# A graph network kernel whose messages are written back into their PSUM bank and scanned from there

## The chip, the cores and the metric

One core of one Trainium2 chip. The metric is device time in microseconds for one execution, the lower the better. Engines in the rows: PE is TensorE (PEld its weight load), DVE is VectorE, ACT is ScalarE, POOL is GpSimd, SP is the sync engine, which only issues DMAs here.

## The reference, cut to what matters

`x` has 100,000 nodes of 64 features; 25,000 edges join random pairs of them, sorted by destination in the inputs. Two residual layers run one after the other, each followed by a layer normalisation:

```python
def L1(x, edge_index, edge_feat, ...):
    row, col = edge_index
    m_input = concatenate([x[row], x[col], edge_feat])
    h = silu(m_input @ We1.T + be1)
    m_ij = silu(h @ We2.T + be2)
    agg = segment_sum(m_ij, row, num_segments=x.shape[0])
    h2 = silu(concatenate([x, agg]) @ Wn1.T + bn1)
    return h2 @ Wn2.T + bn2

x = layernorm(x + L0(x, edge_index, edge_weight, edge_weight_n2, ...))
x = layernorm(x + L1(x, edge_index, edge_attr_32, ...))
```

`L0` weighs each edge by the similarity of its two ends and sums over the edges of a node. The change lies in `L1`: `m_ij` are the messages, and `agg` sums them over the edges of one node.

## The kernel before, in words

The kernel is written with its own semaphores; each engine has a list of work of its own, and every `wait` line in the source is a wait on another engine's (or a DMA's) count. The edges are sorted by their source node first. Then:

- **First phase** (`body_a`, with the `dense_...` steps between): all nodes go through both layers as if they had no edges, in 98 chunks; and the edges, in 49 groups of 4 x 128, go through the first layer's edge part, with sums per node scattered to DRAM.
- **Second phase** (`body_b`, from about 1040 us on): the 49 groups once more, from the last to the first, for the second layer's edge part and for the final values of the nodes that have edges.

In the second phase each step `i` of the engines' loops works on several groups at once, by lag: the sums of group `i`, the hidden layer and messages of `i - 2`, the message sums and node layer of `i - 3`, the output of `i - 4`. Per step:

- GpSimd (lines 503 to 514) issues 4 gathers (L455, through `gather`) of propagated sums for group `i`, each one indirect DMA of 128 rows, and 4 scatters (L463, through `scatter_some`) of finished rows to the output, for group `i - 7`. The gathers wait for `b_v` of three groups earlier, the scatters for `b_out`. The profile shows the gathers by the tile that they fill (xg or zd).
- TensorE: transposes into p_x (L661), the first message layer into p_w (L667, L669), the node layer into p_e (L674, behind a wait for the message sum, L672), transposes of the running sums into p_s (L679), **the second message layer into p_z (L684)**, transposes of the new x into p_t (L689) and the output layer into p_o (L699).
- ScalarE: copies of flags, the silu of the first message layer (L872), of the node layer (L876), the square for the variance (L880), **the silu of the messages (L891) from p_z into the SBUF tile `mt`** (half of x1d), the square of the output (L895), and the copy of the transposed x (L899).
- VectorE: reductions for the variances (L1282 of L880's square, L1285 of L895's), a reciprocal square root in eight small steps (`rsqrt_step`) with the larger work between them, **the scan that sums messages along the edges of a node (L1294)**, run backwards over 64 x 512 elements as state = more x state + message, a second scan of the same kind over the first layer's messages in p_x (L1307), the scaling by the root (L1316), the output (L1319), and the sums of gathered rows with the stored ones (L1324, L1327; L1327 is the one that waits for the gather and releases ScalarE's L880).

The tile `more` of L1294 (the flags that say whether the next edge has the same node) is one of four SBUF tiles used in turn; the state enters through the SBUF tile `carry`.

Of the kernel before, what the change touches and what calls it, by code (L numbers as in the profile page):

```python
# [8 lines left out]
ACT = mybir.ActivationFunctionType  # L9
# [22 lines left out]
def wait(eng, sem, value):  # L32

    if isinstance(value, int) and value <= 0:
        return
    eng.wait_ge(sem, value)
    eng.nop(nofuse=True)
# [33 lines left out]
def gnn(nc, x, src, dst, edge_attr, edge_w, edge_w2, W, b, deg_coeff, coeff_param, scale_param,  # L71
        We1, be1, We2, be2, Wn1, bn1, Wn2, bn2, out):
    N, F = x.shape
# [43 lines left out]
    with ctx:  # L117
        def sb(name, shape, dt=F32):
            return ctx.enter_context(nc.sbuf_tensor(name, shape, dt))

        def ps(name):
            return ctx.enter_context(nc.psum_tensor(name, [P, 512], F32))

        def sem(name):
# [33 lines left out]
        be2_col = sb("be2_col", [F, 1])  # L158
# [28 lines left out]
                    for k in range(RING)]  # L187
# [16 lines left out]
        xt = [sb(f"xt{q}", [P, G * P]) for q in range(2)]  # L204
# [11 lines left out]
        carry = sb("carry", [F, 2])  # L216
# [11 lines left out]
        x1d = [sb(f"x1d{q}", [P, R * F]) for q in range(2)]  # L228
# [7 lines left out]
        pl = [a[:, :].rearrange("p (g f) -> p g f", g=G) for a in (xd, xdt)]  # L236
        x1e = sqd[:, :].rearrange("p (g f) -> p g f", g=G)
        ht = x1d[0][:, :]
        mt = x1d[1][0:F, :]
        mores = [x1t[0:F, :], hd[0:F, :], od[0:F, :], links[:, :]]  # L240
        efg = vd[0][:, 0:P]
        eft = vd[1][:, 0:P]
# [4 lines left out]
        p_t, p_x, p_w, p_z, p_s, p_d, p_e, p_o = (ps(n) for n in  # L247
                                                  ("p_t", "p_x", "p_w", "p_z", "p_s", "p_d", "p_e", "p_o"))
# [35 lines left out]
        def live(i):  # L284

            return not isinstance(i, int) or 0 <= i < GROUPS
# [10 lines left out]
        def back(i):  # L297

            return bass.ds(i * -G + (GROUPS - 1) * G, G)
# [32 lines left out]
        def flipped(a):  # L332

            n = a.shape[-1]
            assert a.ap[-1][0] == 1
            return bass.AP(a.tensor, a.offset + (n - 1), list(a.ap[:-1]) + [[-1, n]])
# [182 lines left out]
        def _(pe):  # L519
# [17 lines left out]
            def rows_in_psum(p, kind, n):  # L537
                mm(p[:, 0:n * F], ones_b[:, :], rows8[:, kind, 0:n, :].rearrange("a r f -> a (r f)"),
                   start=True, stop=False)
# [113 lines left out]
            def body_b(i, r, h, k):  # L653
                q = r % 2
                if live(i):
                    wait(pe, b_pl[q], (h + 1) * 16)
                    wait(pe, b_more, i + 1)
                    wait(pe, b_mores, i)
                    wait(pe, b_run, i)
                    for j in range(G):  # L660
                        last_mm = tr(p_x[:, j * P:(j + 1) * P], pl[q][:, j, :], ident[:, :])  # L661
                    last_mm.then_inc(b_pl_ps, 1)
                if live(i - 2):
                    wait(pe, b_xt, i - 2 + 1)
                    wait(pe, b_eft, i - 2 + 1)
                    wait(pe, b_h, i - 2)
                    mm(p_w[:, :], wt[:, 0, :], xt[q][:, :], start=True, stop=False)  # L667
                    for j in range(G):
                        last_mm = mm(p_w[:, j * P:(j + 1) * P], wt[:, 1 + j, :], eft, start=False, stop=j == G - 1)  # L669
                    last_mm.then_inc(b_h_ps, 1)  # L670
                if live(i - 3):
                    wait(pe, b_agg, i - 3 + 1)  # L672
                    wait(pe, b_n, i - 3)
                    mm(p_e[:, :], wt[:, 6, :], xt[1 - q][:, :], start=True, stop=True).then_inc(b_n_ps, 1)  # L674
                if live(i):
                    wait(pe, b_run, i + 1)
                    wait(pe, b_v, i)
                    for j in range(G):
                        last_mm = tr(p_s[:, j * F:(j + 1) * F], run[q][:, j * P:(j + 1) * P], ident[0:F, 0:F])  # L679
                    last_mm.then_inc(b_sum_ps, 1)  # L680
                if live(i - 2):
                    wait(pe, b_h, i - 2 + 1)
                    wait(pe, b_m, i - 2)
                    mm(p_z[:, :], wt[:, 5, :], ht, start=True, stop=True).then_inc(b_m_ps, 1)  # L684
                if live(i - 1):
                    wait(pe, b_x1, i)
                    wait(pe, b_xt, i - 1)
                    for j in range(G):
                        last_mm = tr(p_t[:, j * P:(j + 1) * P], x1e[:, j, :], ident[:, :])  # L689
                    last_mm.then_inc(b_xt_ps, 1)  # L690
                    wait(pe, b_ef, i)
                    wait(pe, b_eft, i - 1)
                    tr(p_d[:, 0:P], efg, ident[:, :]).then_inc(b_ef_ps, 1)
                if live(i - 3):
                    wait(pe, b_n, i - 3 + 1)
                    wait(pe, b_out, i - 3)
                    rows_in_psum(p_o, ROW_N2, G)
                    for j in range(G):
                        last_mm = mm(p_o[:, j * F:(j + 1) * F], xt[1 - q][:, j * P:(j + 1) * P], n2x[:, :], start=False,  # L699
                                     stop=j == G - 1)  # L700
                    last_mm.then_inc(b_o_ps, 1)
# [5 lines left out]
        def _(act):  # L707
            A = nc.scalar.activation
# [139 lines left out]
            def flags(i, q):  # L848

                if live(i):  # L850
                    wait(act, b_pl_ps, i - 1)
                    nc.scalar.copy(pl[q][:, :, F:2 * F],
                                   more_too[:, bass.ds(i * -G + GROUPS * G, G)].unsqueeze(2).to_broadcast([P, G, F]))\
                        .then_inc(b_more, 1)

            def body_b(i, r, h, k):
                q = r % 2
                if isinstance(i, int) and i == 0:
                    flags(0, 0)
                if isinstance(i, int) and i == 2:  # L860
                    act.wait_ge(od_out, 16 * CHUNKS)
                    act.wait_ge(a_run, GROUPS)
                if live(i):
                    wait(act, b_pl_ps, i + 1)
                    wait(act, b_agg, i - 3)
                    nc.scalar.copy(mores[r], p_x[F:P, :]).then_inc(b_mores, 1)
                if not isinstance(i, int) or i + 1 < GROUPS:
                    flags(i + 1, 1 - q)
                if live(i - 2):
                    wait(act, b_h_ps, i - 2 + 1)  # L870
                    wait(act, b_m_ps, i - 2)
                    A(ht, p_w[:, :], ACT.Silu, bias=be1_col[:, :]).then_inc(b_h, 1)  # L872
                if live(i - 3):
                    wait(act, b_n_ps, i - 3 + 1)
                    wait(act, b_carry, i - 3 + 1)
                    A(xt[1 - q][0:F, :], p_e[0:F, :], ACT.Silu, bias=bn1_col[0:F, :]).then_inc(b_n, 1)  # L876
                if live(i):
                    wait(act, b_v, i + 1)
                    wait(act, b_var, i)
                    A(sq[:, :, :], wh[:, :, :], ACT.Square).then_inc(b_sq, 1)  # L880
                if live(i - 1):
                    wait(act, b_ef_ps, i)
                    wait(act, b_h_ps, i - 1)
                    nc.scalar.copy(eft, p_d[:, 0:P]).then_inc(b_eft, 1)
                if live(i):
                    wait(act, b_ef_ps, i)
                    nc.scalar.copy(efg.rearrange("p (g f) -> p g f", g=G), edge[:, back(i), 0:EF]).then_inc(b_ef, 1)
                if live(i - 2):
                    wait(act, b_m_ps, i - 2 + 1)
                    wait(act, b_agg, i - 2)  # L890
                    A(mt, p_z[0:F, :], ACT.Silu, bias=be2_col[:, :]).then_inc(b_m, 1)  # L891
                if live(i - 3):
                    wait(act, b_o_ps, i - 3 + 1)
                    wait(act, b_var2, i - 3)
                    A(sqo, p_o[:, 0:G * F], ACT.Square).then_inc(b_sqo, 1)  # L895
                if live(i - 1):
                    wait(act, b_xt_ps, i)
                    wait(act, b_o_ps, i - 3 + 1)
                    nc.scalar.copy(xt[1 - q][:, :], p_t[:, :]).then_inc(b_xt, 1)  # L899
# [9 lines left out]
        def _(dve):  # L909
            V = nc.vector  # L910
            TT, TS, STT, TTS = V.tensor_tensor, V.tensor_scalar, V.scalar_tensor_tensor, V.tensor_tensor_scan
# [365 lines left out]
            def body_b(i, r, h, k):  # L1277
                q = r % 2
# [12 lines left out]
                    rsqrt_step(ch, 0, NE)  # L1291
                if live(i - 3):
                    wait(dve, b_m, i - 3 + 1)
                    TTS(flipped(xt[1 - q][0:F, :]), flipped(mores[(r + 1) % 4]), flipped(mt), carry[:, q:q + 1],  # L1294
                        ALU.mult, ALU.add).then_inc(b_agg, 1)
                if roots:
                    rsqrt_step(ch, 1, NE)
# [59 lines left out]
```

## Time and profile before

| | |
|---|---|
| time of three runs, us | 1571.92 median (1570.53 to 1573.29) |
| time of the profiled execution, us | 1570.61 |
| its span in the profile, us | 1568.8 |
| second phase, first gather to last scatter | 1043.5 to 1562.5 |
| busy, GpSimd | 1186.2 us (76%) in 1190 instructions |
| busy, VectorE | 1098.6 us (70%) |
| busy, TensorE matmuls | 1056.7 us (67%) |
| busy, ScalarE | 719.9 us (46%) |
| DMA over the span | 146.67 MB, 93 GB/s |

The span is what the profile covers; the profiled execution's own time is 1.8 us more. Busy shares are means over both phases, so each phase has to be read by itself. A row of the timeline gives the start, the duration, the engine, the line, what is written and read, and in brackets how long the engine had been idle and who released it; "issue" means that the profile shows nobody that it waited for.

### The profile page before, as it was taken

Reading aid. Unit: us, or ns where it says so; the run is one execution under the profiler, and the core shown is the slowest. Engines: PE = TensorE matmul, PEld = TensorE weight load, DVE = VectorE, ACT = ScalarE, POOL = GpSimd, SP = SyncE. Lnnn points to the kernel's source line nnn. Section 1 sums busy time; section 2 is a strip of 40 time slices with the busy share of each in tenths; the row PEclk is TensorE's granted clock in tenths of the full one; section 3 lists DMA queues with packets and bytes.
Section 4 is the critical chain, followed back from the end, with each engine's and each line's share of the span. In section 5 each row is a group of like instructions: output and inputs, shape, how many; then the busy total and the mean of one; then the engine's idle time right before and its main releaser. Section 6 shows DMA issues by size and latency. Waiting matters only on the chain. (4 is left out here: it accounts for less than half of the span.)

```text
span 1568.8 us, 30100 instructions
## 1 busy us (share of the span) xinstructions
PE 1056.7 (67%) x6217; PEld 799.9 (51%) x6217; DVE 1098.6 (70%) x3621; ACT 719.9 (46%) x1524; POOL 1186.2 (76%) x1190
## 2 busy tenths in 40 slices
PE   0114666788777878686877777727777777776772
PEld 0103445667566766575766666524445444444541
DVE  7776766788867767677777776737777766666662
ACT  2003444666555646464655555414554444444341
POOL 7777777677777777777777777757777777777776
PEclk9999999999999989898999998859999998888886
DMA  7985544333333333333333333222111111111110
GB/s 171 368 327 158 160 137 142 97 104 99 102 83 100 99 87 105 83 97 88 98 92 94 93 99 81 73 50 43 39 41 37 38 38 35 37 32 37 33 26 20
DMA packets 130382, 146.67 MB, mean 93 GB/s; under 512 B 77396, under 2 KB 80097, under 8 KB 130118
## 3 DMA queue, kind: packets, MB, share of 16 engines
q1 hardware_dynamic: 78128, 77.98, 16.6%
q0 software_dynamic: 37632, 41.31, 12.1%
q10 hardware_dynamic: 14486, 25.90, 4.4%
q8 instruction: 46, 0.75, 0.2%
q14 instruction: 90, 0.74, 0.2%
HBM read 65.11 MB, written 80.48 MB: 93 GB/s over the span
## 5 line engine op out<-in xcount | busy, mean ns | idle before, releaser
L459 POOL DMA_INDIRECT prop_sums<-sm,sum_at x196 | 200.4, 1022 | 67.7 <-issue 57.0
L455 POOL DMA_INDIRECT xg<-in_x_dram,src_at x196 | 195.1, 995 | 66.8 <-issue 57.6
L455 POOL DMA_INDIRECT y_all<-in_x_dram,dst_i x196 | 193.3, 986 | 59.6 <-issue 59.6
L455 POOL DMA_INDIRECT xg<-edge_rows,edge_at x196 | 191.2, 976 | 59.7 <-issue 59.4
L579 PE MATMUL p_t<-x1t,wt 128*128 128x512 f32 x196 | 109.6, 641 | 99.4 <-ACT x1t L769 99.4
L667 PE MATMUL p_w<-xt,wt 128*128 128x512 f32 x98 | 67.9, 782 | 101.2 <-ACT xt L899 101.2
L455 POOL DMA_INDIRECT xg<-prop_sums,dst_at x100 | 101.7, 1017 | 32.1 <-issue 31.8
L760 ACT ACTIVATE sqd<-p_e 128x512 f32<-128x512 f32 x98 | 58.5, 597 | 142.7 <-PE p_e L545 92.5
L463 POOL DMA_INDIRECT out_dram<-sm,out_at x100 | 100.6, 1006 | 30.5 <-issue 29.9
L455 POOL DMA_INDIRECT zd<-prop_sums,dst_at x96 | 100.7, 1049 | 29.3 <-issue 29.3
L545 PEld LDWEIGHTS p_e<-z_w,xdt 128*128 128x128 f32 x784 | 116.5, 213 | 5.4
L463 POOL DMA_INDIRECT out_dram<-vd,out_at x96 | 96.8, 1009 | 29.3 <-issue 28.9
L545 PE MATMUL p_e<-z_w,xdt 128*128 128x128 f32 x784 | 115.9, 296 | 0.0
L545 PEld LDWEIGHTS p_o<-n_w,hd 128*128 128x128 f32 x784 | 108.4, 200 | 4.1
L545 PE MATMUL p_o<-n_w,hd 128*128 128x128 f32 x784 | 108.5, 283 | 0.0
L776 ACT ACTIVATE hd<-p_t,bn_col 128x512 f32<-128x512 f32 x98 | 67.4, 687 | 82.7 <-PE p_t L579 82.3
L1255 DVE TENSOR_TENSOR_SCAN run<-links,run,p_x 64x512 f32<-64x512 f32 x48 | 61.0, 1271 | 61.9 <-ACT links L842 61.9
L1159 DVE TENSOR_REDUCE raw<-sqv 128x8 f32<-128x512 f32 x98 | 66.4, 677 | 44.8 <-ACT sqv L783 44.8
L880 ACT ACTIVATE sq<-wh 128x512 f32<-128x512 f32 x49 | 30.9, 630 | 136.5 <-DVE wh L1327 136.5
L579 PEld LDWEIGHTS p_t<-x1t,wt 128*128 128x128 f32 x196 | 30.1, 194 | 121.2 <-issue 121.2
L669 PEld LDWEIGHTS p_w<-vd,wt 128*128 128x128 f32 x392 | 72.2, 259 | 32.2 <-issue 32.2
L872 ACT ACTIVATE x1d<-p_w,be_col 128x512 f32<-128x512 f32 x49 | 33.7, 687 | 114.7 <-PE p_w L669 114.7
(241 smaller groups left out, 3090.7 us busy)
## 6 DMA issues: line engine op xcount, KB each, us to landing
prop_sums<-y_all SPq DMA_DIRECT2D x49, 512.0 KB, 6.1
xd<-in_x_dram SPq DMA_DIRECT2D x98, 256.0 KB
out_dram<-od ACTq DMA_DIRECT2D x98, 256.0 KB
edge_rows<-y_all SPq DMA_DIRECT2D x14, 686.0 KB, 4.3
prop_sorted<-sm SPq DMA_DIRECT2D x49, 128.0 KB
xd<-prop_sorted SPq DMA_DIRECT2D x25, 128.0 KB, 2.2
y_all<-in_x_dram,dst_i POOLq DMA_INDIRECT x196, 3.8
xg<-in_x_dram,src_at POOLq DMA_INDIRECT x196
```

What stands on the lines that cost most here:

```text
L455: nc.gpsimd.indirect_dma_start(to, None, table, bass.IndirectOffsetOnAxis(ap=index, axis=0))\
L459: nc.gpsimd.indirect_dma_start(table, bass.IndirectOffsetOnAxis(ap=index, axis=0), of, None)\
L463: nc.gpsimd.indirect_dma_start(table, bass.IndirectOffsetOnAxis(ap=index, axis=0), of, None, bounds_check=N - 1, oob_is_err=False).then_in ...
L545: last_mm = mm(p[:, s], left[:, s], right, start=False, stop=k == 3)
L579: mm(p_t[:, :], wt[:, 7, :], x1t[:, :], start=True, stop=True).then_inc(hd_ps, 1)
L667: mm(p_w[:, :], wt[:, 0, :], xt[q][:, :], start=True, stop=False)
L669: last_mm = mm(p_w[:, j * P:(j + 1) * P], wt[:, 1 + j, :], eft, start=False, stop=j == G - 1)
L760: A(sqd[:, :], p_e[:, :], ACT.Square).then_inc(sqd_set, 1)
L776: A(hd[:, :], p_t[:, :], ACT.Silu, bias=bn1_col[:, :]).then_inc(hd_set, 1)
L872: A(ht, p_w[:, :], ACT.Silu, bias=be1_col[:, :]).then_inc(b_h, 1)
L1159: V.tensor_reduce(raw[:, V2], r8(sqv), AXX, ALU.add).then_inc(var2_set, 1)
L1255: TTS(run[1 - q][:, :], links[:, :], p_x[0:F, :], 0.0 if isinstance(i, int) and i == 1 else run[q][:, G * P - 1:G * P], ALU.mult, ALU.add)\
```

## The change

The silu of the messages writes its result into the PSUM bank that it reads, and the message scan reads it there. The SBUF tile `mt` goes. TensorE's next matmul into that bank waits for the message sum (`b_agg`) of the group before instead of its silu (`b_m`), and ScalarE no longer waits for `b_agg` ahead of the silu.

```diff
@@ -236,7 +236,6 @@
         ht = x1d[0][:, :]
-        mt = x1d[1][0:F, :]
@@ -680,7 +679,7 @@
                 if live(i - 2):
                     wait(pe, b_h, i - 2 + 1)
-                    wait(pe, b_m, i - 2)
+                    wait(pe, b_agg, i - 2)
                     mm(p_z[:, :], wt[:, 5, :], ht, start=True, stop=True).then_inc(b_m_ps, 1)
@@ -887,8 +886,7 @@
                 if live(i - 2):
                     wait(act, b_m_ps, i - 2 + 1)
-                    wait(act, b_agg, i - 2)
-                    A(mt, p_z[0:F, :], ACT.Silu, bias=be2_col[:, :]).then_inc(b_m, 1)
+                    A(p_z[0:F, :], p_z[0:F, :], ACT.Silu, bias=be2_col[:, :]).then_inc(b_m, 1)
@@ -1291,7 +1289,7 @@
                 if live(i - 3):
                     wait(dve, b_m, i - 3 + 1)
-                    TTS(flipped(xt[1 - q][0:F, :]), flipped(mores[(r + 1) % 4]), flipped(mt), carry[:, q:q + 1],
+                    TTS(flipped(xt[1 - q][0:F, :]), flipped(mores[(r + 1) % 4]), flipped(p_z[0:F, :]), carry[:, q:q + 1],
                         ALU.mult, ALU.add).then_inc(b_agg, 1)
```

## Rows read from the trace of the kernel before

**Rows 1.** Busy time by stretch: whole phase, 16 rounds, 23 steps, one step.

```profile
core 0: us, PE busy (x) PEld busy (x) DVE busy (x) ACT busy (x) POOL busy (x), PEclk, DMA share, GB/s
1043.52:1562.52 519.00, 361.65 (x1752) 232.59 (x1752) 339.09 (x907) 223.13 (x488) 399.84 (x392) 0.87 0.15 35
1094.71:1260.81 166.10, 126.65 (x658) 82.06 (x657) 124.05 (x331) 82.12 (x181) 127.09 (x128) 0.94 0.16 39
1272.89:1522.12 249.23, 179.86 (x828) 115.81 (x827) 159.22 (x414) 104.82 (x230) 193.15 (x184) 0.84 0.15 34
1338.60:1348.90 10.30, 6.89 (x29) 4.21 (x30) 7.16 (x18) 4.56 (x10) 7.85 (x8) 0.83 0.17 37
```

**Rows 2.** Timeline of one locked step (start us, duration us, engine, line).

```profile
1367.61 0.94 POOL L455 DMA_INDIRECT zd<-prop_sums,dst_at  x1 [0.30 <-issue]
...
1370.17 0.46 DVE L1327 TENSOR_TENSOR wh<-zd,y_all 128x256 f32<-128x256 f32 x1 [1.74 <-DMA zd<-prop_sums,dst_at]
...
1371.66 0.68 ACT L891 ACTIVATE x1d<-p_z,be_col 64x512 f32<-64x512 f32 x1
...
1372.25 0.37 ACT L895 ACTIVATE sqv<-p_o 128x256 f32<-128x256 f32 x1
...
1372.71 0.42 DVE L1285 TENSOR_REDUCE raw<-sqv 128x4 f32<-128x256 f32 x1 [0.52 <-ACT sqv L895]
...
1373.62 1.28 DVE L1294 TENSOR_TENSOR_SCAN xt<-x1t,carry,x1d 64x512 f32<-64x512 f32 x1
...
1374.06 1.65 POOL L455 DMA_INDIRECT zd<-prop_sums,dst_at  x1 [0.30 <-issue]
...
1375.59 1.27 DVE L1307 TENSOR_TENSOR_SCAN run<-links,run,p_x 64x512 f32<-64x512 f32 x1
1376.01 0.97 POOL L455 DMA_INDIRECT zd<-prop_sums,dst_at  x1 [0.30 <-issue]
...
1377.93 0.69 DVE L1316 TENSOR_TENSOR sqd<-wh,ry 128x512 f32<-128x512 f32 x1 [0.17 <-DVE ry L1121]
...
1378.27 1.12 PE L684 MATMUL p_z<-x1d,wt 128*128 128x512 f32 x2
1378.53 0.94 POOL L455 DMA_INDIRECT zd<-prop_sums,dst_at  x1 [0.30 <-issue]
```

**Rows 3.** Timeline of a step whose first gather is not stretched.

```profile
1342.44 1.35 DVE L1294 TENSOR_TENSOR_SCAN xt<-hd,carry,x1d 64x512 f32<-64x512 f32 x1
1342.54 0.99 POOL L455 DMA_INDIRECT xg<-prop_sums,dst_at  x1 [0.30 <-issue]
...
1346.37 0.94 POOL L455 DMA_INDIRECT xg<-prop_sums,dst_at  x1 [0.31 <-issue]
```

**Rows 4.** Timeline: other stretched transfers, two of them with their VectorE neighbour.

```profile
1055.96 0.69 DVE L1316 TENSOR_TENSOR sqd<-wh,ry 128x512 f32<-128x512 f32 x1
1056.07 1.41 POOL L455 DMA_INDIRECT zd<-prop_sums,dst_at  x1 [0.30 <-issue]
...
1067.77 1.46 POOL L455 DMA_INDIRECT xg<-prop_sums,dst_at  x1 [0.30 <-issue]
...
1272.89 0.43 DVE L1327 TENSOR_TENSOR wh<-xg,y_all 128x256 f32<-128x256 f32 x1 [0.41 <-DMA xg<-prop_sums,dst_at]
1272.95 1.25 POOL L463 DMA_INDIRECT out_dram<-vd,out_at  x1 [0.30 <-issue]
```

**Rows 5.** Timeline: an early and the last L1327, and a scatter of the tail.

```profile
1072.64 0.41 DVE L1327 TENSOR_TENSOR wh<-zd,y_all 128x256 f32<-128x256 f32 x1
...
1522.12 0.42 DVE L1327 TENSOR_TENSOR wh<-xg,y_all 128x256 f32<-128x256 f32 x1 [0.88 <-DMA xg<-prop_sums,dst_at]
...
1543.52 0.98 POOL L463 DMA_INDIRECT out_dram<-sm,out_at  x1 [0.30 <-DVE vd L1319]
```

**Rows 6.** ScalarE groups by line: busy us, mean ns, idle before, releaser.

```profile
L880 ACT ACTIVATE sq<-wh 128x512 f32<-128x512 f32 x49 | 30.9, 630 | 136.5 <-DVE wh L1327 136.5
L826 ACT ACTIVATE sq<-p_w 128x512 f32<-128x512 f32 x49 | 29.3, 597 | 22.3 <-PE p_w L623 21.0 <-issue 1.3
```

## The prediction

> **What bounds the kernel now.** I read the grouped stretches first. Over the second phase GpSimd is busy 399.8 of 519.0 us in 392 instructions [rows 1]. The 119.2 us left are 0.304 us for each, and that is the 0.30 us that every one of its rows shows ahead of it, put down to issue [rows 2, 3]. So GpSimd waits for nobody in this phase; it issues one indirect transfer after another (4 gathers and 4 scatters a group). VectorE is busy 339.1, TensorE 361.7, ScalarE 223.1 [rows 1]. The phase can become shorter only if GpSimd's rows become shorter.
>
> Then the timeline of one step. VectorE waits 1.74 us at L1327 for the gather, so it has slack and is locked to GpSimd's rhythm [rows 2]. The first gather of the next group takes 1.65 us where others take 0.94 to 0.99 [rows 2, 3]. It starts 0.44 us after the message scan L1294 has started, and ends 0.81 us after the scan's end at 1374.90. A gather that started 0.10 us after such a scan's start took 0.99, and there the scan took 1.35 instead of 1.28 [rows 3]. Other rows stretch likewise: 1.41 for a gather that starts 0.11 us into L1316, 1.25 for a scatter that starts 0.06 us into L1327 [rows 4]. All three VectorE instructions read two SBUF tensors. The other scan, L1307, has the same form and size (64x512, one tensor each in SBUF and PSUM) and takes 1.27 against 1.28; the gather that starts 0.42 us into it takes 0.97 [rows 2]. I went through all GpSimd starts inside L1307: 47, and none is stretched. Reading: **while VectorE runs an instruction with two SBUF tensors, a GpSimd transfer that starts then waits for its end, and a PSUM operand lifts this.** The Trainium skill says so too (SBUF — State Buffer, "Who interferes with whom": with two SBUF inputs VectorE contends with a GpSimd instruction that reads SBUF).
>
> The same section infers that such an instruction leaves the generation of DMA descriptors alone (rival B). The 1.65 us row speaks against it.
>
> **The change, part by part.**
> Scan L1294 from PSUM: its own duration by L1307 1.27 for 1.28, nothing. What it gives is GpSimd's stretches.
> (a) Locked steps, from L1327 at 1272.89 to that at 1522.12: 23 steps, GpSimd busy 193.15. A step in which nothing is stretched has 7.85 us for its 8 transfers [rows 1]. 193.15 - 23 x 7.85 = 12.6. Two scatters stretched by L1327 (0.25 each, one of them in rows 4) stay: **12.1 us** saved.
> (b) Opening: the gather at 1067.77 took 1.46 instead of 0.94 [rows 4], beside L1294: **0.5**.
> (c) Between them VectorE is behind and runs at its own pace. 16 rounds of GpSimd took 127.09, 16 x 7.85 = 125.6, so 1.5 us are stretches of about 0.1 [rows 1]. They arise since a VectorE step (9.08 us, below) is a little over seven issues of GpSimd, so that GpSimd's starts drift until they meet a blocking instruction's tail. With L1294 gone they drift on to L1316's tail (which already costs some of them about 0.07). I take a quarter, **0.4**; ends 0 and 1.5.
> (d) The tail after the last gather: its last results come from VectorE just in time (the scatter at 1543.52 is released by L1319 [rows 5]), so GpSimd's stretches there (0.4 in all) are counted at 0; ends 0 and 0.4.
>
> Silu L891 into PSUM: 0.68 us now [rows 2]. No row shows an activation that writes PSUM. Nearest: a Square of 128x512 into the same SBUF tile takes 0.630 from SBUF and 0.597 from PSUM [rows 6], so one side moved to PSUM is worth 0.03. I take -0.03; ends -0.07 (twice that) and +0.68 (reading and writing one bank take turns, the silu doubles). It matters at one place: ScalarE does the square L895 right behind it, and VectorE waits 0.52 us for that ahead of L1285 [rows 2]; any change x of the silu moves VectorE's step by x. Cover: the 1.74 us wait at L1327. The Trainium skill (ScalarE: Activation LUTs, "Step-by-step: what each stage is for") calls PSUM the lower-latency destination; no row here shows it.
>
> Waits: ScalarE's wait for the message sum goes. TensorE's wait ahead of L684 changes from the silu to the message sum of the group before; TensorE has waited for that same value at L672 in the same step, so nothing new is queued behind it. The bank p_z is held until the scan ends (1374.90) instead of until the silu ends; the next matmul into it starts at 1378.27 [rows 2], 3.4 us later. All 0. If the message sum came over 3.4 us later, TensorE would wait there and L689 and L699 behind it.
>
> **What may give it back.** With the first gather unstretched the fourth comes earlier and could meet L1316. From rows 2: the fourth gather ends at 1368.55, the next first starts at 1374.06, 5.51 later; unstretched, the fourth starts 3.83 after the first (1342.54 to 1346.37 [rows 3]). 1374.06 + 3.83 = 1377.89; L1316 starts at 1377.93. So GpSimd starts 0.04 us first, and goes unstretched; with the silu at -0.03 still by 0.01. Thin. In the pair of rows 3 VectorE started 0.10 us first and GpSimd was still unstretched; in rows 4 a lead of 0.11 and one of 0.06 gave the stretch. VectorE's start relative to the gather's landing varies, in a few steps by +0.2 to +0.4, which is the safe side.
>
> **Sum.** 12.1 + 0.5 + 0.4 = 13.0. The profiled execution took 1570.61 (span 1568.8): 1557.6. That execution lies 1.3 below the median of the three runs, 1571.92; a run of the changed kernel may lie as much above.
>
> **Rivals.**
> A, L1316 takes L1294's place. If VectorE gains a few hundredths more, L1316 starts first and the fourth gather takes 1.41 instead of 0.94 in every locked step: 23 x 0.47 = 10.8 given back, **1568.4**. For: the margin above. Against: the gather's landing and L1316 move together, and delays go the safe way. It needs the lead to hold in all steps; in a quarter of them it is 1560. By the same section of the Trainium skill (whichever starts first gets the port) this is what would happen. 12%.
> B, the change does not do what it says: the stretch comes from something that both scans' starts share, not from the second SBUF tensor. Time **1570.6**. Against: the 47 unstretched starts. 7%. The Trainium skill's inference named above would come out at this time too, for another reason: nothing to gain.
> C, slower: ScalarE reading and writing one PSUM bank in one instruction. VectorE left alone steps in 9.08: (1272.89 - 0.41 of wait - 1072.64)/22 [rows 4, 5]. It would then reach the last L1327 at 1272.48 + 23 x 9.08 = 1481.3, against 1522.12 now: 40.8 us of room over 45 steps, 0.91 a step. After the change the room is 27.8, 0.62. So a doubled silu (+0.68) costs 45 x 0.06 = 3 and leaves 1560; from +0.91 (a silu of 1.6 us) it is slower than before; a silu of three times the length (+1.36) gives 45 x (1.36 - 0.91) = 20 more, **1591**. Nothing in the rows speaks for it. 4%.
> D, some mixture (L1316 in some steps, new phases between the two engines): 1559 to 1566. 9%.
> The forecast: 68%.
>
> **How the numbers follow.** 0.2% is 3.1 us, about what a measurement of this kernel can tell from no change. Faster by more: forecast, D and a little of A, 0.80. Within: most of A, B, 0.16. Slower: C, 0.04. The range reaches from 1555.0 (all of (c) and (d) saved: 1556.1, and 1 us for what the two engines' new phases may give besides) to 1568.5 (A); B, C and spread between runs stay out.
>
> **What the profile would show.** Right: the first gathers of locked steps at 0.99; GpSimd busy about 387 in 392 transfers; its idle time still 0.30 each; L1294 at 1.27; L1316 starting within 0.1 us after a gather; VectorE's wait at L1327 shorter, some 1.1. Wrong: gathers at 1.4 beside L1316 (A); at 1.65 beside L1294 (B); L891 over 1.3 and no wait for the gather at L1327 (C).

## The result and the profile after

The changed kernel takes 1557.54 us (median of four runs, 1555.96 to 1559.39) against 1572.06 (four runs, 1570.53 to 1573.29) for the kernel before: ratio 0.9909, 95% interval 0.9891 to 0.9926. It is faster by 0.9%, and the median is where the prediction put it (1557.6). How much of that agreement is earned, the row durations tell. A row of GpSimd that takes longer than its usual 0.94 to 1.02 us is called stretched, and what it takes beyond that is its stretch. The locked steps are those in which VectorE waits for a gather and so follows GpSimd's rhythm; the lock is where they begin. Steps are numbered from 0 to 48.

The view of busy time by window of the changed kernel: from its first gather of the second phase to the end of its last scatter, then the same divided at the 26th L1325 (L1327 before), and from there to the last one.

```profile
core 0: us, PE busy (x) PEld busy (x) DVE busy (x) ACT busy (x) POOL busy (x), PEclk, DMA share, GB/s
1044.64:1551.30 506.66, 363.20 (x1752) 236.55 (x1752) 338.93 (x907) 222.91 (x488) 387.58 (x392) 0.86 0.16 36
1044.64:1273.84 229.20, 166.68 (x856) 108.12 (x856) 164.50 (x440) 109.38 (x240) 175.46 (x177) 0.91 0.17 39
1273.84:1511.01 237.17, 180.30 (x834) 118.39 (x832) 159.52 (x415) 104.72 (x230) 181.03 (x184) 0.84 0.16 36
```

The phase is 12.3 us shorter (506.66 for 519.00), and GpSimd's busy time is 12.3 us shorter too (387.58 for 399.84 [rows 1]), in the same 392 transfers. The other engines do what they did: VectorE 338.9 for 339.1, ScalarE 222.9 for 223.1. The 23 locked steps hold 12.1 of it: 237.17 for 249.23 long, 181.03 for 193.15 busy.

The timeline of one locked step of the changed kernel, to be laid beside [rows 2] (the lines are up to two lower):

```profile
1367.36 0.45 DVE L1325 TENSOR_TENSOR wh<-zd,y_all 128x256 f32<-128x256 f32 x1 [1.11 <-DMA zd<-prop_sums,dst_at]
...
1368.83 0.65 ACT L889 ACTIVATE p_z<-p_z,be_col 64x512 f32<-64x512 f32 x1
1369.41 0.37 ACT L893 ACTIVATE sqv<-p_o 128x256 f32<-128x256 f32 x1
...
1370.79 1.27 DVE L1292 TENSOR_TENSOR_SCAN xt<-x1t,carry,p_z 64x512 f32<-64x512 f32 x1
1371.23 0.99 POOL L454 DMA_INDIRECT zd<-prop_sums,dst_at  x1 [0.30 <-issue]
...
1375.05 0.94 POOL L454 DMA_INDIRECT zd<-prop_sums,dst_at  x1 [0.30 <-issue]
1375.09 0.69 DVE L1314 TENSOR_TENSOR sqd<-wh,ry 128x512 f32<-128x512 f32 x1 [0.17 <-DVE ry L1119]
```

The first gather still starts 0.44 us into the message scan, and now takes 0.99 instead of 1.65. The fourth gather starts 0.04 us ahead of the scaling L1314 and takes 0.94: the thin margin of the prediction (0.04 without the silu's gain, 0.01 with it). VectorE waits 1.11 for the gather instead of 1.74.

Most of what is left of stretches in the changed kernel sits where VectorE still runs behind GpSimd. One instance, from the timeline:

```profile
1244.82 0.69 DVE L1314 TENSOR_TENSOR sqd<-wh,ry 128x512 f32<-128x512 f32 x1 [0.17 <-DVE ry L1119]
1245.27 1.09 POOL L462 DMA_INDIRECT out_dram<-vd,out_at  x1 [0.30 <-issue]
```

Before the 26th L1325 there are some 18 of them beside L1314, 3.1 us together. In the kernel before it was some 18 beside the message scan (2.4 us) and 4 beside L1316 (0.7), also 3.1.

### The profile page after: what moved, and what is told of

Its sections match the earlier page's. It is cut to its first block and busy times, and to the rows that moved or that the text cites. A ratio compares the mean times of both kernels' runs of the same rounds, so it can differ in the third digit from the quotient of the medians.

```text
span 1557.5 us, 30052 instructions
## 1 busy us (share of the span) xinstructions
PE 1060.8 (68%) x6217; PEld 805.9 (52%) x6217; DVE 1099.4 (71%) x3621; ACT 719.8 (46%) x1524; POOL 1173.6 (75%) x1190
## 5 line engine op out<-in xcount | busy, mean ns | idle before, releaser
L454 POOL DMA_INDIRECT xg<-prop_sums,dst_at x100 | 96.4, 964 | 32.1 <-issue 31.8
L454 POOL DMA_INDIRECT zd<-prop_sums,dst_at x96 | 93.8, 977 | 29.3 <-issue 29.3
L668 PEld LDWEIGHTS p_w<-vd,wt 128*128 128x128 f32 x392 | 76.5, 273 | 34.3 <-issue 34.3
```

The lines of the kernel that those rows point to most:

```text
L454: nc.gpsimd.indirect_dma_start(to, None, table, bass.IndirectOffsetOnAxis(ap=index, axis=0))\
```

## The experiments

The time of a run also moves with the first phase, which the change doesn't touch: in the 13 profiles of this study the first gather of the second phase lies anywhere between 1041.3 and 1046.6 us. So the table gives, beside the times, the length of the second phase (first gather to the end of the last scatter) and GpSimd's busy time in it, each from one profiled execution. Where a kernel was profiled twice or should not differ, these lengths agree within 0.8 us (506.66, 505.90 and 506.58; 519.00 and 519.02).

| kernel | time, us (median) | ratio to before, 95% | phase, us | GpSimd busy, us |
|---|---|---|---|---|
| before | 1572.06 | | 519.00 | 399.84 |
| changed | 1557.54 | 0.9909 (0.9891 to 0.9926) | 506.66 | 387.58 |
| changed, again | 1559.44 | 0.9914 (0.9896 to 0.9932) | 505.90 | 386.81 |
| silu in PSUM, scan from SBUF | 1571.56 | 0.9992 (0.9983 to 1.0002) | 519.02 | 399.84 |
| silu in SBUF, scan from PSUM | 1558.51 | 0.9903 (0.9888 to 0.9917) | 506.58 | 387.40 |
| before, square ahead of silu | 1566.28 | 0.9957 (0.9944 to 0.9970) | 513.47 | 394.37 |
| changed, square ahead of silu | 1561.86 | 0.9920 (0.9907 to 0.9933) | 509.02 | 389.96 |
| the same and a small copy on VectorE | 1562.99 | 0.9946 (0.9931 to 0.9961) | 510.87 | 391.68 |
| changed, lead on purpose | 1560.63 | 0.9927 (0.9903 to 0.9950) | 509.90 | 390.74 |
| changed, one extra silu | 1560.02 | 0.9934 (0.9916 to 0.9953) | 507.46 | 388.39 |
| changed, two extra silus | 1584.32 | 1.0082 (1.0063 to 1.0101) | 533.40 | 383.59 |
| before, other scan from SBUF | 1613.35 | 1.0276 (1.0252 to 1.0301) | 558.18 | 439.10 |
| changed, roots in PSUM | 1555.19 | 0.9897 (0.9878 to 0.9917) | 503.64 | 384.48 |

The kernel before was run beside each; its medians were 1573.5 (the first four experiments below: both halves, both swaps), 1570.07 (small copy, extra silus, other scan) and 1572.6 (lead on purpose, roots in PSUM, changed again). The ratios can be compared across the groups, the medians only within one.

### The two halves of the change

```diff
 silu in PSUM, scan from SBUF (against the changed kernel)
+        mt = x1d[1][0:F, :]
-                    TTS(..., flipped(mores[(r + 1) % 4]), flipped(p_z[0:F, :]), carry[:, q:q + 1],
+                    TTS(..., flipped(mores[(r + 1) % 4]), flipped(mt), carry[:, q:q + 1],
```

> The change's first half alone: the silu writes into the PSUM bank, with the changed waits, but the message scan reads the old SBUF tile, so the messages are left out of the sums (the tile holds finite values of the first phase). Theory 1 (the scan's second SBUF input makes GpSimd's transfers wait): the time is that of the kernel before, about 1572, ratio 0.998 to 1.002; first gathers of locked steps at about 1.65 us, GpSimd's busy time in the second phase about 399; the silu at 0.646 as in the changed kernel. Theory 2 (the gain comes from the silu's place, its 0.036 us or the waits): about 1558, ratio 0.991.

```diff
 silu in SBUF, scan from PSUM (against the changed kernel)
+        mt = x1d[1][0:F, :]
-                    A(p_z[0:F, :], p_z[0:F, :], ACT.Silu, bias=be2_col[:, :]).then_inc(b_m, 1)
+                    A(mt, p_z[0:F, :], ACT.Silu, bias=be2_col[:, :]).then_inc(b_m, 1)
```

> The other half alone: the silu writes the SBUF tile as before, the scan reads the PSUM bank, so it sums what the matmul left there, without the silu (the silu is left out of the messages, though it is still computed). Theory 1: all of the gain, about 1557 to 1559, ratio 0.989 to 0.993; first gathers at 0.99 us, GpSimd busy about 387. Theory 2: about 1572.

The first half alone gives nothing, 0.9992, the second all, 0.9903. Timeline of the first half, silu in PSUM and scan from SBUF:

```profile
1373.28 1.27 DVE L1293 TENSOR_TENSOR_SCAN xt<-x1t,carry,x1d 64x512 f32<-64x512 f32 x1
1373.71 1.65 POOL L455 DMA_INDIRECT zd<-prop_sums,dst_at  x1 [0.30 <-issue]
```

Timeline of the second half, silu in SBUF and scan from PSUM:

```profile
1370.36 1.27 DVE L1293 TENSOR_TENSOR_SCAN xt<-x1t,carry,p_z 64x512 f32<-64x512 f32 x1
1370.79 0.99 POOL L455 DMA_INDIRECT zd<-prop_sums,dst_at  x1 [0.30 <-issue]
```

Same engines, same lead of the scan (0.43 us in both), same scan duration; only the place of the scan's second tensor differs, and with it 1.65 or 0.99. The first half has the changed waits and the silu's new place (it takes 0.646 instead of 0.682 there, too) and keeps the old time, so these are worth nothing.

### The scan's start moved: the square ahead of the silu

```diff
 before, square ahead of silu (the same in the changed kernel)
+                if live(i - 3):
+                    wait(act, b_o_ps, i - 3 + 1)
+                    wait(act, b_var2, i - 3)
+                    A(sqo, p_o[:, 0:G * F], ACT.Square).then_inc(b_sqo, 1)
                 if live(i - 2):
                     ...
                     A(mt, p_z[0:F, :], ACT.Silu, bias=be2_col[:, :]).then_inc(b_m, 1)
-                if live(i - 3):
-                    wait(act, b_o_ps, i - 3 + 1)
-                    wait(act, b_var2, i - 3)
-                    A(sqo, p_o[:, 0:G * F], ACT.Square).then_inc(b_sqo, 1)
```

> The kernel before with ScalarE's square of the output (L895) put ahead of the silu of the messages (L891); the result stays the reference's. Theory 1 says that only a GpSimd transfer that starts while the scan runs is stretched, and only to the scan's end. VectorE no longer waits for the silu's 0.58 us, so the scan starts about 1.0 us before the first gather instead of 0.42 and ends about 0.27 after its start: a stretch of about 0.1 instead of 0.67 in some 17 to 23 locked steps, so 10 to 12 us less: about 1561, ratio 0.992 to 0.995. A rival that the scan's two SBUF inputs slow GpSimd wherever they lie in the step: about 1572.

> The changed kernel with the same swap on ScalarE. Theory 1: nothing more to gain, since GpSimd is the bound: the scaling L1316 (L1314 there) moves to about 0.55 us before the fourth gather and ends 0.14 after its start, too early to stretch it by more than 0.05: 1556 to 1559, ratio 0.989 to 0.993. Rival, that VectorE's and ScalarE's chain still sets part of the time: 45 steps by 0.5 us shorter would show as more than 5 us less, under 1552.

Timeline of the kernel before with the swap:

```profile
1343.86 1.28 DVE L1294 TENSOR_TENSOR_SCAN xt<-hd,carry,x1d 64x512 f32<-64x512 f32 x1
1344.84 1.10 POOL L455 DMA_INDIRECT xg<-prop_sums,dst_at  x1 [0.30 <-issue]
```

The scan leads by 0.98 instead of 0.44, and the gather takes 1.10 instead of 1.65. With no work and no buffer changed the second phase is 5.5 us shorter (513.47 for 519.00). Less than the 10 to 12 expected: in the locked steps the stretches beside the scan fell from 12.4 to 4.0 us as expected, but VectorE's step is shorter by half a microsecond, so ahead of the lock its scan met GpSimd's starts at other places, where 9 stretches cost 5.6 us (two of them 1 us each) instead of 2.4.

In the changed kernel the same swap costs: phase 509.02 for 506.66, 2.4 us, three times what two profiles of one kernel differ by; in the times it is not settled, since the ratio 0.9920 lies above 0.9909 but the intervals overlap. I had expected no difference. The timeline of one step shows who came in:

```profile
1344.43 0.69 DVE L1314 TENSOR_TENSOR sqd<-wh,ry 128x512 f32<-128x512 f32 x1 [0.17 <-DVE ry L1119]
1344.75 1.19 POOL L454 DMA_INDIRECT xg<-prop_sums,dst_at  x1 [0.30 <-issue]
```

The scaling leads the fourth gather by 0.32 here (by 0.30 to 0.52 in most steps, not the 0.55 worked out) and stretches it to 1.19; 24 such rows in the locked steps cost 3.7 us. That is rival A, in its mild form. That a faster VectorE saves no time also fits a phase whose end VectorE's chain does not set.

### Rival A on purpose

```diff
 the same and a small copy on VectorE (against the changed kernel with the swap)
-B_STEPS = 36
+B_STEPS = 40
+                if roots:
+                    ch.mark(V.tensor_copy(sc1[:, :], n2[:, :, 0]))
                 if live(i - 3):
                     wait(dve, b_m, i - 3 + 1)
```

> The changed kernel with the swap on ScalarE and, ahead of VectorE's message scan, one small extra copy (128x4) that moves what follows by about 0.25 us. In the run with the swap alone the scaling L1314 leads the fourth gather by 0.3 to 0.5 us and stretches it by 0.05 to 0.25. Theory 1: the lead becomes 0.05 to 0.25, the fourth gather takes 1.25 to 1.45 in nearly every locked step, 20 to 27 of them at 0.4, so GpSimd is busy 6 to 9 us more than the 389.6 of the swap alone, and the time is about 1567, ratio 0.994 to 0.998: the rival of the prediction, made on purpose, gives most of the gain back though VectorE's work grew by only 49 small copies that have slack. If phases don't matter: as the swap alone, 1561, ratio 0.992.

The edit did not do what it was made for: it moved the scan by only 0.05 us, since the copy fell into the idle time between VectorE's small instructions. The leads were 0.2 to 0.5, and the 27 stretches of the locked steps 0.05 to 0.35, 4.8 us together; the phase is 1.9 us longer than with the swap alone.

```diff
 changed, lead on purpose (against the changed kernel with the swap)
                     wait(act, b_var2, i - 3)
+                    nc.scalar.copy(msgl[:, :, :].rearrange("p g f -> p (g f)")[:, 0:360],
+                                   wt[:, :, :].rearrange("p k f -> p (k f)")[:, 0:360])
                     A(sqo, p_o[:, 0:G * F], ACT.Square).then_inc(b_sqo, 1)
```

> The rival of the prediction made on purpose, by another way than the copy on VectorE, which moved the scan by only 0.05 us: the changed kernel with the swap, and a copy of 128x360 ahead of ScalarE's square of the output, so that VectorE starts its scaling about 0.1 to 0.15 us ahead of the fourth gather instead of 0.04 behind. Theory 1: that gather takes 1.35 to 1.45 in most locked steps, 20 to 23 of them at 0.4 to 0.47: 8 to 11 us of the gain given back, 1565 to 1569, ratio 0.995 to 0.999. If the lead doesn't matter: as the changed kernel, ratio 0.991.

Timeline of a step in which the lead is there (0.046 us, unrounded):

```profile
1405.41 0.69 DVE L1315 TENSOR_TENSOR sqd<-wh,ry 128x512 f32<-128x512 f32 x1 [0.17 <-DVE ry L1120]
1405.45 1.47 POOL L454 DMA_INDIRECT zd<-prop_sums,dst_at  x1 [0.30 <-issue]
```

With so small a lead the fourth gather takes 1.47. In the changed kernel it is 0.04 us the other way and the gather takes 0.94. The price per step is as the rival had it, 0.5 us. The total is not: 3.2 us of phase given back instead of 8 to 11 (4.0 against the changed kernel of the same group, 505.90). VectorE's steps were slower and uneven in this kernel, so it caught up with GpSimd only at step 35, and of the steps after that 9 had the lead (4.2 us).

### How much room ScalarE and VectorE have

```diff
 changed, one extra silu (two: another one like it, into msgl)
                     wait(act, b_m_ps, i - 2 + 1)
+                    A(mt, p_z[0:F, :], ACT.Silu, bias=be2_col[:, :])
                     A(p_z[0:F, :], p_z[0:F, :], ACT.Silu, bias=be2_col[:, :]).then_inc(b_m, 1)
```

> The changed kernel with a second silu of the same bank into spare SBUF ahead of the real one: ScalarE and so VectorE 0.58 us longer a step. By the prediction's room (0.62 us a step until VectorE's chain sets the end) nothing is lost but for new phases: 1556 to 1561, ratio 0.989 to 0.993. If VectorE's chain were the bound: 45 x 0.58 = 26 more, 1583.

> The changed kernel with two such extra silus, 1.16 us longer a step. By the same room the chain of VectorE and ScalarE sets the end: 45 x 1.16 - 27.8 = 24 more than the changed kernel, about 1582, ratio 1.005; VectorE hardly ever waits for a gather. If there is more room than worked out: under 1575.

With one extra silu the phase is 0.8 us longer (507.46 for 506.66). VectorE catches up with GpSimd's gathers only in step 46, where it was step 25 before and about 26 in the changed kernel: the room of 0.62 us a step is nearly used up and not exceeded. With two, the time is 1584.32, 26.8 more than the changed kernel where 24 was worked out. What waits for whom has turned round (the view of waits, second phase, two extra silus):

```profile
DVE raw L1286 <- ACT sqv L896: 87.8, 49, 4.9
ACT sq L880 <- DVE wh L1328: 79.3, 49, 10.8
POOL out_dram L463 <- DVE vd L1320: 16.2, 4, 6.4
POOL out_dram L463 <- DVE sm L1320: 14.1, 4, 5.3
DVE wh L1328 <- DMA xg<-prop_sums,dst_at: 8.0, 1, 8.0
```

VectorE waits for a gather once, for the first; GpSimd, which waited for nobody, waits for VectorE's outputs. And GpSimd's busy time is the lowest of all, 383.59: fewer stretches, yet a slower kernel, since GpSimd is no longer the bound.

### The other scan into SBUF

```diff
 before, other scan from SBUF
-                    TTS(flipped(run[q][:, :]), flipped(mores[r]), flipped(p_x[0:F, :]),
+                    TTS(flipped(run[q][:, :]), flipped(mores[r]), flipped(msgl[0:F, :, :].rearrange("p g f -> p (g f)")),
```

> The kernel before, with the other scan (L1307, over the first layer's messages) reading a stale SBUF tile instead of the PSUM bank, so those sums are left out of the result; sizes and waits are the same. Theory 1 (a second SBUF input is what counts): GpSimd's second gather starts 0.42 us into that scan and is stretched from 0.97 to about 1.65 in the 17 or more locked steps: 12 to 16 us more, 1584 to 1589, ratio 1.007 to 1.011. Rival (it is something of L1294 alone): 1573, ratio 1.000.

The mechanism is as told: with its second tensor in SBUF this scan, which never stretched a transfer, now does. In the timeline two gathers in a row are stretched, one by each scan.

```profile
1300.68 1.27 DVE L1294 TENSOR_TENSOR_SCAN xt<-links,carry,x1d 64x512 f32<-64x512 f32 x1
1301.11 1.65 POOL L455 DMA_INDIRECT zd<-prop_sums,dst_at  x1 [0.30 <-issue]
...
1302.65 1.28 DVE L1307 TENSOR_TENSOR_SCAN run<-od,run,msgl 64x512 f32<-64x512 f32 x1
1303.06 1.64 POOL L455 DMA_INDIRECT zd<-prop_sums,dst_at  x1 [0.30 <-issue]
```

The size was missed by far: 39 us more in the phase and 43 in the median against the kernel before of the same group, not 12 to 16. GpSimd's busy time grew by the same 39.3 (439.10 for 399.84). Stretches beside L1307 cost 29.7 us over 47 transfers, not 17 of them; and since GpSimd was slower, VectorE caught up with it at step 17 instead of 25, so more steps were locked, and the stretches beside L1294 grew from 15.2 to 23.1 us.

### The scaling with a PSUM operand as well

```diff
 changed, roots in PSUM
-B_STEPS = 36
+B_STEPS = 40
+        root_ps = p_d[:, 2 * P:2 * P + 2 * G]
                     ch.need(ch.root)
+                    ch.need(ch.mark(V.tensor_copy(root_ps, ry[:, 0:2 * G])))
-                    TT(halves(x1e), halves(wh[:, :, :]), bc(ry[:, 0:2 * G], F), ALU.mult).then_inc(b_x1, 1)
+                    TT(halves(x1e), halves(wh[:, :, :]), bc(root_ps, F), ALU.mult).then_inc(b_x1, 1)
```

> The changed kernel, and the scaling L1314 too gets one PSUM operand: VectorE copies the 8 columns of roots that it needs into unused columns of the bank p_d (128x8, one more small instruction in the chain of a step, some 0.3 us, which has 0.62 us of room) and the scaling reads them there. Theory 1: the 18 + 2 stretches beside L1314 (3.1 and 0.6 us of GpSimd in the changed kernel) go. But what made most of them is the drift of the two engines' rhythms, which may find the next blocking instruction, L1325: 3.7 us less if it doesn't, nothing if it does. I expect 1 to 3.5 us less than the changed kernel in the same job, GpSimd busy 384 to 387. Rival: the longer VectorE chain costs more than it gives: slower than the changed kernel by 1 us or more.

> The changed kernel once more, as the mark for the other two on this chip: ratio 0.989 to 0.993, GpSimd busy 387 in the second phase.

```profile
1041.74:1545.38 503.64, 348.06 (x1752) 222.41 (x1752) 346.63 (x959) 222.98 (x488) 384.48 (x392) 0.90 0.16 36
```

This row of its view of busy time by window shows the phase at 503.64, 2.3 less than in the changed kernel of the same group (505.90) and 3.0 less than in its first profile, with 52 more VectorE instructions, which take 7.7 us more than in that profile (346.63 for 338.93). No transfer is stretched beside the scaling; 9 are beside L1328, the last large instruction with two SBUF tensors, 1.5 us together. So part of the drift did find the next blocker. By the times it is 1555.19 against 1559.44; the ratios to before, 0.9897 (0.9878 to 0.9917) and 0.9914 (0.9896 to 0.9932), overlap. The phase is shorter in the one profile; whether the times are shorter is not settled.

## Why the prediction was right, point by point

- **The bound and the mechanism.** Shown: half of the change alone gives all or nothing by the place of the scan's second tensor, and the opposite exchange on the other scan costs 39 us of phase. Why a PSUM operand lifts the wait, in the sense of what the two engines share, no run here shows.
- **(a) Locked steps, 12.1.** Measured 12.1 (193.15 to 181.03 busy, 249.23 to 237.17 long).
- **(b) Opening, 0.5, and (c) the steps in which VectorE is behind, 0.4.** This is the part of the sum that failed: the time from the first gather to the 26th L1327 became 0.2 shorter (229.20 for 229.37), not 0.9. The stretches in it did not go, they moved from the message scan to the scaling: 3.1 us before and after. The argument of (c), that GpSimd's starts drift on to the scaling, was right and its quarter too generous; (b) was wrongly taken for a case of its own: the gather of [rows 4] that lost 0.5 us beside the scan is followed, in the changed kernel, by one at 1072.6 that loses 0.3 beside the scaling.
- **(d) The tail at nothing.** 40.40 us before from the last L1327 to the end of the phase, 40.29 after: right.
- **The silu at -0.03.** It takes 0.646 instead of 0.682, -0.036; reading and writing one bank in one instruction costs nothing that these rows show.
- **The margin.** The fourth gather started 0.03 to 0.08 us ahead of the scaling in 13 of the 23 locked steps and 0.22 to 0.53 ahead in eight, and was unstretched in all 21; in two (steps 25 and 29) the scaling led by 0.28 to 0.29 and the gather took 1.22 and 1.23, 0.6 us together, for which the sum had no term. The margin was less thin than the prediction had it: a scaling that starts first by up to 0.042 us does not stretch the gather either (last section), so there were about 0.08 us to lose, not 0.04.
- **The sum.** The profile says 12.3 where the prediction said 13.0. That the median of the runs came within 0.1 of the forecast is luck: the changed kernel's profiled execution took 1559.39, 11.2 less than the one of before, since its second phase began 1.1 us later; the medians differ by 14.5, 2.2 more than the phase gives. Where the runs without a profile lost or gained the rest isn't recorded; in the profiles what varies is the first phase.
- **Rivals.** A exists, at the price per step that was given, but the time given back depends on how many steps are locked and on the lead in each, which its 23 x 0.47 took as fixed; in the kernels that made it happen it was 2 to 4 us. B and C did not come. C's room held: 0.62 us a step was worked out, an extra 0.58 cost 0.8 us of phase and an extra 1.16 cost 26.7, where 24 was worked out.

## What to carry to other kernels

Where GpSimd issues indirect DMAs back to back and its idle time is all "issue", look at the durations of single rows, not at waits: a row that takes 1.65 where its neighbours take 0.97 is waiting, and the first suspect is the instruction that runs beside it on VectorE and reads two SBUF tensors. Giving such an instruction one operand in PSUM removed the wait here, and moving its start made it smaller; then look in the timeline for the next instruction with two SBUF tensors that GpSimd's starts will meet, because two engines with different rhythms drift until they find it. And once GpSimd is freed, the gain ends where the other engine's own chain takes over: work that room out before spending it.

This kernel has more of it. In the first phase GpSimd issues 784 transfers, busy for 780.0 of the 1033.7 us that they span in the kernel before, and waits over 0.35 us for anybody only five times (16.6 us). There two scalings of 128x512 read two SBUF tensors each, L1134 and L1140. Timeline:

```profile
502.15 0.68 DVE L1140 TENSOR_TENSOR od<-vd,ry 128x512 f32<-128x512 f32 x1
502.27 1.42 POOL L455 DMA_INDIRECT xg<-edge_rows,edge_at  x1 [0.31 <-issue]
```

75 transfers beside these two take over 1.03 us, 23.5 us beyond 0.98 each, about twice what the change gained. No run tried to remove them, so what it would be worth is open. Two SBUF tensors are also not the only suspect: during the kernel's setup a transfer that started 0.65 us into a cast with one SBUF input took 1.56.

```profile
126.93 1.39 DVE L1060 CAST rows<-left 1x2048 bf16<-1x2048 f32 x1
127.58 1.56 POOL L455 DMA_INDIRECT y_all<-in_x_dram,dst_i  x1 [0.30 <-issue]
```


## What the runs showed of the hardware that was not expected

- Who waits is decided within a few hundredths of a microsecond, and starting first is not enough for VectorE. In the second phase of the 13 profiles every transfer that started up to 0.042 us after the scaling went unstretched, and the scaling took up to 0.77 instead of 0.69; every one that started 0.046 to 0.12 after it took 1.39 to 1.49, and the scaling 0.69. With the message scan in SBUF the change came later, at 0.098: up to there the transfer was unstretched and the scan took up to 1.35 (the pair of [rows 3]), but for one at 0.098 that took 1.93; at 0.102 the transfer took 1.96. Why the two instructions differ is open. The view of the timeline of the kernel with the small copy, at a lead of 0.042:

```profile
1091.35 0.77 DVE L1316 TENSOR_TENSOR sqd<-wh,ry 128x512 f32<-128x512 f32 x1 [0.17 <-DVE ry L1119]
1091.40 0.98 POOL L462 DMA_INDIRECT out_dram<-sm,out_at  x1 [0.30 <-issue]
```

- GpSimd's hold works the other way, too. The small scaling of the variances (128x12, one SBUF tensor and constants, usually 0.17 us) took 0.44 in a step of the changed kernel when it started 0.55 us into a scatter:

```profile
1462.34 0.98 POOL L462 DMA_INDIRECT out_dram<-sm,out_at  x1 [0.30 <-issue]
...
1462.89 0.44 DVE L1125 TENSOR_SCALAR rv<-raw 128x12 f32<-128x12 f32 x1
```

  It is a rule of all 13 profiles: the instruction took 0.17 when it started 0.04 to 0.51 us into a transfer, and 0.38 to 0.47 in all 31 cases when it started 0.53 to 0.57 into one, which is until about the transfer's end. So it needs no second SBUF tensor to be held up by GpSimd. What GpSimd does in the last half of a transfer that holds it was not tried.
- An engine that is not the bound still changes the bound's time through where its instructions fall: one and the same reordering on ScalarE made the second phase of the kernel before 5.5 us shorter and that of the changed kernel 2.4 us longer, each by one profile.
